# A gated cross-attention block with a LoRA-expert layer: last folds moved to TensorE, last layer in halves, router chain shortened, queues reordered

### Which function is being tuned?

```python
def attention(query, kv, Wq, bq, Wkv, bkv, Wo, bo):       # 32 heads, 8 key/value heads, width 128
    q = (query @ Wq + bq).reshape(B, L, NKV, G, HDIM)     # G = 4
    k_, v_ = jnp.split(kv @ Wkv + bkv, 2, axis=-1)        # 1601 keys
    scores = jnp.einsum('blkgd,bmkd->bkglm', q, k) * scale
    attn = jax.nn.softmax(scores, axis=-1)
    o = jnp.einsum('bkglm,bmkd->blkgd', attn, v).reshape(B, L, NHEAD * HDIM)
    return o @ Wo + bo

def ffn(x, W_base, b_base, W_router, A_stack, B_stack):   # 512 -> 512, 8 experts of rank 16, top 2
    probs = jax.nn.softmax(xf @ W_router.T, axis=-1)
    topk_p, topk_i = jax.lax.top_k(probs, 2)
    topk_p = topk_p / jnp.sum(topk_p, axis=-1, keepdims=True)
    combine = jnp.sum(one_hot(topk_i, 8) * topk_p[..., None], axis=1)
    h = jnp.einsum('nd,erd->ner', xf, A_stack) * combine[..., None]
    return xf @ W_base.T + b_base + jnp.einsum('ner,eor->no', h, B_stack) * 2.0

x = x + tanh(g_xattn) * attention(layernorm(x), ctx, ...)
x = x + tanh(g_ffn) * ffn(layernorm(x), ...)
```

### What does the change do?

In the last group, the maximum is folded over the partitions by four TensorE transposes, one VectorE reduction and four more transposes instead of VectorE's transposes and small steps; the sums of groups 6 and 7 are folded in that way too, and group 7's fold is issued ahead of its last value products. Group 7's normalisation and split go in halves of 256 columns. The gated base bias (`tgbb`) is made before the last normalisation; the addition that uses it (`f_x1b`) now waits for the normalised `xn`. The router's chain after the exponential has five VectorE operations instead of seven. The base layer's fourth product now precedes the hidden layer's transpose, and base layer, last output operation and store each go in two halves of 256 columns. Group 7's first `Wo` half is split before its `p_lo`, and the last `keep_warm` has 26 products instead of 42. Beside this, the fixed orders of all four compute engines' queues are rewritten from the start to the end (some 400 lines of the diff, of which a few are shown).

```diff
 # sync
-        sp.wait_ge(f_fin, 1)
-        sp.dma_start(out, f_o[:, :]).then_inc(f_st, 16)
+        for i in range(2):
+            half = slice(i * DM // 2, (i + 1) * DM // 2)
+            sp.wait_ge(f_fin, i + 1)
+            sp.dma_start(out[:, half], f_o[:, half]).then_inc(f_st, 16)
 # gpsimd
+        split_wo(g + 1, 0)
         for kt in range(0, 13):
             p_lo(g + 1, kt)
-        for i in range(0, 2):
-            split_wo(g + 1, i)
+        split_wo(g + 1, 1)
...
+        pool.wait_ge(f_xn_s, 1)
         pool.wait_ge(f_bias, 1)
         pool.wait_ge(o_add, KVH)
         pool.tensor_tensor(f_x1b[:, :], acc[:, :], tgbb[:, :], ALU.add).then_inc(f_x1b_s, 1)
 # scalar, end
+        inverse_rows(g)
         o_hi(g)
-        inverse_rows(g + 1)
-        o_hi(g + 1)
+        for k in range(0, 2):
+            last_inverse(k)
+        for k in range(0, 2):
+            last_o_hi(k)
 # vector
+        def row_max(g):
+            dve.wait_ge(mt_mm, 1)
+            dve.tensor_reduce(mrow[:, :], bank(B_M).rearrange("p (h n) -> p h n", h=GQ), AX.X, ALU.max)\
+               .then_inc(mr_s, 1)
...
+        def last_normalise(i):
+            half = halves_of_q(i)
+            dve.wait_ge(pv_mm, KT * KVH)
+            dve.wait_ge(rc_s, 2 + i)
+            dve.tensor_tensor(q_nat[:, half], pv_bank(KVH - 1)[:, half], rrow[:, half], ALU.mult).then_inc(on_s, 1)
+
+        def last_o_lo(i):
+            half = halves_of_q(i)
+            dve.wait_ge(o_hi_s, KVH + i)
+            dve.scalar_tensor_tensor(oT[1][:, half], q_nat[:, half], bv[:, KVH - 1:KVH],
+                                     f32(oT[0][:, half]), ALU.add, ALU.subtract).then_inc(o_split, 1)
...
-        max_flip(g + 1)
-        max_quadrant(g + 1)
-        max_halves(g + 1)
-        max_quarters(g + 1)
-        max_spread(g + 1)
+        row_max(g + 1)
...
+        row_inverse(g)
+        for kt in range(10, 13):
+            running_sum(g + 1, kt)
         normalise(g)
-        for kt in range(11, 13):
-            running_sum(g + 1, kt)
+        row_inverse(g + 1)
         o_lo(g)
-        row_inverse(g + 1)
-        normalise(g + 1)
-        o_lo(g + 1)
+        gated_base()
+        for k in range(0, 2):
+            last_normalise(k)
+        for k in range(0, 2):
+            last_o_lo(k)
         accumulate(g)
         accumulate(g + 1)
-        dve.tensor_scalar(tgbb[:, :], bb[:, :], tg[:, 1:2], None, ALU.mult).then_inc(f_bias, 1)
...
-        step(dve.tensor_scalar(sm[:, 2:3], sm[:, 1:2], 1.0 / LORA_SCALE, 1.0 / LORA_SCALE, ALU.mult, ALU.add))
-        step(dve.reciprocal(sm[:, 34:35], sm[:, 2:3]))
-        step(dve.tensor_tensor(sm[:, 35:36], sm[:, 34:35], sm[:, 1:2], ALU.mult))
+        dve.tensor_scalar(sm[:, 2:3], sm[:, 1:2], 1.0 / LORA_SCALE, 1.0 / LORA_SCALE, ALU.mult, ALU.add)\
+           .then_inc(f_den, 1)
-        dve.tensor_scalar(sm[:, 40:48], iota_e[:, :], sm[:, 32:33], sm[:, 34:35],
-                          ALU.is_equal, ALU.mult).then_inc(f_top1, 1)
-        step(dve.tensor_scalar(sm[:, 48:56], iota_e[:, :], sm[:, 33:34], sm[:, 35:36],
-                               ALU.is_equal, ALU.mult))
-        step(dve.tensor_tensor(sm[:, 56:64], sm[:, 40:48], sm[:, 48:56], ALU.add))
+        dve.tensor_scalar(sm[:, 48:56], iota_e[:, :], sm[:, 33:34], sm[:, 1:2], ALU.is_equal, ALU.mult)\
+           .then_inc(f_second, 1)
+        dve.reciprocal(sm[:, 34:35], sm[:, 2:3]).then_inc(f_den, 1)
+        dve.scalar_tensor_tensor(sm[:, 56:64], iota_e[:, :], sm[:, 32:33], sm[:, 48:56], ALU.is_equal, ALU.add)\
+           .then_inc(f_second, 1)
...
+        for i in range(2):
+            half = slice(i * DM // 2, (i + 1) * DM // 2)
+            dve.wait_ge(f_mm, i + 1)
+            dve.scalar_tensor_tensor(f_o[:, half], base_bank(i), tg[:, 1:2], f_x1b[:, half], ALU.mult, ALU.add)\
+               .then_inc(f_fin, 1)
 # tensor, inside a group: one place of many
-                keys(g + 1, 0)
                 query(g + 1)
-                keys(g + 1, 1)
+                for c in range(0, 2):
+                    keys(g + 1, c)
                 query_transposes(g + 1)
...
 # tensor, the last group
         for kt in range(5, 13):
             scores(g + 1, kt)
-        for kt in range(0, 13):
+        max_transposes(g + 1)
+        values(g, 0)
+        max_spread(g + 1)
+        row_sums(g)
+        for kt in range(1, 13):
             values(g, kt)
-        for kt in range(0, 13):
+        for kt in range(0, 10):
             values(g + 1, kt)
+        inverse_spread(g)
+        values(g + 1, 10)
         row_sums(g + 1)
-        for h in range(0, 2):
-            project(g, h)
+        for kt in range(11, 13):
+            values(g + 1, kt)
         inverse_spread(g + 1)
-        for h in range(2, 4):
+        for h in range(0, 4):
             project(g, h)
         keep_warm(16)
         for h in range(0, 4):
             project(g + 1, h)
-        keep_warm(42)
+        keep_warm(26)
...
-        for k in range(DC - 1):
+        for k in range(DC):
             base_layer(k)
         pe.wait_ge(f_hc_s, 1)
         nc.tensor.transpose(bank(4, P), f_hc[:, :], ident[:, :]).then_inc(f_ht, 1)
-        base_layer(DC - 1)
         pe.wait_ge(f_hT_s, 1)
-        nc.tensor.matmul(bank(2), f_hT[:, :], BT[:, :], start=False, stop=True).then_inc(f_mm, 1)
+        for i in range(2):
+            half = slice(i * DM // 2, (i + 1) * DM // 2)
+            nc.tensor.matmul(base_bank(i), f_hT[:, :], BT[:, half], start=False, stop=True).then_inc(f_mm, 1)
```

More of the change, by code:

```diff
@@ L392, in _ @@
         scaled_bias()
+        for i in range(0, 2):
+            split_wq(1, i)
         clear_score_tail()
-        split_wq(1, 0)
         split_wk(1)
-        split_wq(1, 1)
         for kt in range(0, 2):
@@ L537, in _ @@
             ctx_hi(0, i)
[L538 removed]
+        for i in range(0, 2):
+            ctx_hi(1, i)
+        for k in range(0, 4):
+            first_wq_hi(k)
+        x_hi()
         k_hi(0, 0)
[L540 to L543, removed]
+        for i in range(0, 2):
+            ctx_hi(2, i)
         v_hi(0, 0)
[L545 to L547 removed]
         k_hi(0, 1)
[L549 removed]
+        ctx_hi(3, 0)
+        tanh_gates()
+        ctx_hi(3, 1)
+        v_hi(0, 1)
         q_copy(0)
[L551 to L552 removed]
         q_hi(0)
[L554 to L555 removed]
+        k_hi(0, 2)
+        for kt in range(0, 4):
             evict(0, kt)
[L557 to L561, removed]
+        v_hi(0, 2)
+        evict(0, 4)
         k_hi(0, 3)
[L563 removed]
+        for kt in range(5, 13):
             evict(0, kt)
         v_hi(0, 3)
[L566 to L568 removed]
         q_copy(1)
[L570 to L572 removed]
+        for c in range(0, 2):
+            k_hi(1, c)
+        for b in range(0, 2):
+            exp(0, b)
         q_hi(1)
[L574 to L575 removed]
+        for kt in range(0, 2):
+            p_hi(0, kt)
         exp(0, 2)
[L577 removed]
+        for c in range(2, 4):
+            k_hi(1, c)
+        evict(1, 0)
+        for kt in range(2, 4):
             p_hi(0, kt)
[L579 to L587 removed]
+        for b in range(3, 5):
+            exp(0, b)
+        for kt in range(4, 7):
+            p_hi(0, kt)
+        for kt in range(1, 3):
+            evict(1, kt)
+        exp(0, 5)
+        v_hi(0, 4)
         evict(1, 3)
[L589 to L590 removed]
         for kt in range(7, 9):
@@ L602, in _ @@
             else:
-                p_hi(g - 1, 10)
-                for kt in range(6, 9):
-                    evict(g, kt)
[L606 to L611, removed]
+                for kt in range(10, 12):
+                    p_hi(g - 1, kt)
+                evict(g, 6)
+                v_hi((g + 1) // 2 - 1, 5)
+                evict(g, 7)
+                p_hi(g - 1, 12)
+                for kt in range(8, 11):
+                    evict(g, kt)
+                v_hi((g + 1) // 2 - 1, 6)
+                for kt in range(11, 13):
                     evict(g, kt)
@@ L616, in _ @@
                 q_copy(g + 1)
-                for b in range(0, 3):
+                exp(g, 0)
+                p_hi(g, 0)
+                exp(g, 1)
+                p_hi(g, 1)
+                q_hi(g + 1)
+                for b in range(2, 4):
                     exp(g, b)
+                p_hi(g, 2)
+                k_hi(g + 1, 2)
                 for kt in range(0, 2):
+                    evict(g + 1, kt)
+                p_hi(g, 3)
+                evict(g + 1, 2)
+                for kt in range(4, 6):
                     p_hi(g, kt)
[L621 to L632, removed]
+                for b in range(4, 6):
+                    exp(g, b)
+                for kt in range(6, 9):
                     p_hi(g, kt)
+                exp(g, 6)
+                p_hi(g, 9)
                 for kt in range(3, 5):
                     evict(g + 1, kt)
[L636 to L643, removed]
+                p_hi(g, 10)
+                k_hi(g + 1, 3)
+                p_hi(g, 11)
+                for kt in range(5, 8):
                     evict(g + 1, kt)
```

(103 more changed lines are left out.)

405 lines of the change are left out of this document (206 added, 199 removed).

### What does the profiler show before the change?

One profiled execution on the slowest core, in us unless ns is written; L12 is line 12 of the kernel. 1 busy time (PEld: TensorE's weight loads), 2 busy tenths in 40 slices (PEclk: granted clock), 3 DMA queues, 4 the chain that ended last, 5 costly groups with the idle time before them and its releaser, 6 DMA issues.

```text
span 384.6 us, 7347 instructions; the slowest of 8 cores (383.6 to 384.6 us)
## 1 busy us (share of the span) xinstructions
PE 370.1 (96%) x2025; PEld 318.4 (83%) x2025; DVE 322.0 (84%) x577; ACT 221.9 (58%) x377; POOL 267.5 (70%) x206
## 2 busy tenths in 40 slices
PE   8899999999999999999999999999999999988885
PEld 7899898888888998888888988888888989654672
DVE  1586799999999898789999897799998999899652
ACT  2275529754886366655785366656784468758200
POOL 2503516989699834999799635999799589649910
PEclk9999999999999999999999999999999999998999
DMA  7973030010510150010600231010700300820000
GB/s 175 302 226 110 27 110 29 3 55 2 178 68 3 32 188 27 3 55 3 237 9 2 106 115 28 2 55 2 246 1 3 109 2 1 256 49 1 2 1 27
DMA packets 7720, 27.38 MB, mean 71 GB/s; under 512 B 1152, under 2 KB 3200, under 8 KB 5504
## 3 DMA queue, kind: packets, MB, share of 16 engines
q1 hardware_dynamic: 7680, 26.92, 22.0%
HBM read 26.65 MB, written 0.26 MB: 70 GB/s over the span
## 4 chain that ended last, share of the span: by engine, by line
PE 65%; DVE 17%; issue 10%; ACT 3%; DMA 2%; POOL 1%; SPq 1%; DVEq 1%; ACTq 0%; POOLq 0%
PE psum L1217 21%; PE psum L1218 21%; PE psum L1219 21%; DVE scoresT L850 4%; DVE running_max L773 2%; DMA x_in<-in_x 2%; DVE psum L864 2%; PE psum L1266 1%; ACT pT_hi L521 1%; DVE v_lo L761 1%; ACT scoresT L505 1%; POOL pT_lo L366 1%; DVE swapped_row L808 1%; DVE psum L794 1%; DVE ctx_lo L733 1%
## 5 line engine op out<-in xcount | busy, mean ns | idle before, releaser
L366 POOL TENSOR_TENSOR pT_lo<-scoresT,pT_hi 128x512 fp32r<-128x512 f32 (+1 forms) x104 | 132.1, 1297 | 61.8 <-ACT pT_hi L521 61.8
L490 ACT ACTIVATE scoresT<-psum 128x512 f32<-128x512 f32 (+1 forms) x104 | 61.1, 595 | 44.4 <-PE psum L1219 38.1
L773 DVE TENSOR_TENSOR running_max<-psum,running_max 128x512 f32<-128x512 f32 (+1 forms) x88 | 60.2, 685 | 8.9 <-ACT scoresT L490 7.1
L505 ACT ACTIVATE scoresT<-scoresT 128x1024 f32<-128x1024 f32 (+1 forms) x64 | 55.9, 895 | 17.7 <-DVE scoresT L850 17.7
L850 DVE TENSOR_TENSOR scoresT<-scoresT,psum 128x1024 f32<-128x1024 f32 (+1 forms) x64 | 62.9, 1013 | 0.8
L864 DVE TENSOR_TENSOR psum<-psum,scoresT 128x512 f32<-128x512 f32 x88 | 61.0, 693 | 2.6
L521 ACT ACTIVATE pT_hi<-scoresT 128x512 fp32r<-128x512 f32 (+1 forms) x104 | 61.2, 623 | 2.3 <-PE psum L1219 2.0
L1217 PE MATMUL psum<-wv_hi,ctx_lo 128*128 128x256 f32 (+1 forms) x208 | 58.3, 280 | 0.0
L1218 PE MATMUL psum<-wv_lo,ctx_hi 128*128 128x256 f32 (+1 forms) x208 | 58.1, 279 | 0.0
L1219 PE MATMUL psum<-wv_hi,ctx_hi 128*128 128x256 f32 (+1 forms) x208 | 58.0, 279 | 0.0
L1217 PE MATMUL psum<-pT_hi,v_lo 128*128 128x512 f32 (+1 forms) x104 | 42.4, 408 | 4.0 <-POOL pT_lo L366 4.0
(11 more groups left out here) (140 smaller groups left out, 718.3 us busy)
## 6 DMA issues: line engine op xcount, KB each, us to landing
wq_raw<-in_Wq SPq DMA_DIRECT2D x8, 1024.0 KB, 8.1
wo_raw<-in_Wo SPq DMA_DIRECT2D x7, 1024.0 KB, 7.3
wk_raw<-in_Wk SPq DMA_DIRECT2D x8, 256.0 KB, 2.9
wv_raw<-in_Wv SPq DMA_DIRECT2D x4, 512.0 KB, 3.6
ctx_raw<-in_ctxT SPq DMA_DIRECT2D x4, 402.0 KB, 10.1
last_wo_raw<-in_Wo SPq DMA_DIRECT2D x1, 1024.0 KB, 6.8
WbT<-in_WbT SPq DMA_DIRECT2D x1, 1024.0 KB, 9.9
ctx_raw<-in_ctxT SPq DMA_DIRECT2D x4, 201.0 KB, 5.2
```

Of the source, the lines that this page charges most:

```text
L366: pool.tensor_tensor(lo[0:n, :], sT[0:n, kt, :], f32(hi[0:n, :]), ALU.subtract)\
L490: act.activation(sT[0:n, kt, :], bank(kt % S_RING)[0:n, :], ACT.Copy).then_inc(s_ev, 1)
L505: act.activation(part, part, ACT.Exp).then_inc(ex_s, 1)
L773: dve.tensor_tensor(rmax[0:n, :], bank(kt % S_RING)[0:n, :], so_far, ALU.max).then_inc(mx_s, 1)
```

### How long did it take before?

| what | value |
|---|---|
| time, median of 3 runs | 386.56 us (386.07 to 386.58) |
| the profiled execution's own time, and its span | 386.15 us, 384.6 us (cores 383.6 to 384.6) |
| busy share: TensorE, its weight load, VectorE, ScalarE, GpSimd | 96%, 83%, 84%, 58%, 70% |
| TensorE busy between 20 and 320 us (sum over the windows) | 298.8 of 300 us |
| TensorE busy in 340-350, 350-360, 360-370, 370-385 us | 8.23, 7.67, 9.51, 9.93 us |
| VectorE busy in 340-350, 350-360 us | 10.00, 9.57 us |
| granted clock in 340-350 us, in the other windows | 0.83, 1.00 |
| largest TensorE waits in total | 4.0 us (10 times) for `pT_lo`, 1.9 us at the start for `ident`, 1.2 us for `ctx_lo` |
| last score product of group 7 ends | 333.3 us |
| first VectorE operation of the router, end of the last before the hidden layer's transpose | 376.12 us, 379.12 us |
| transpose of the hidden layer; its copy by ScalarE | 379.26 us; 379.66 to 379.94 us |
| the base layer's last product; the experts' product | from 379.56, from 380.42 us (0.86 and 0.87 us on the chain of waits) |
| the output's last VectorE operation | 381.46 us, 0.75 us |

### Did it help?

Run time stayed within half a per cent, down by 0.44%.

| | before | changed |
|---|---|---|
| time, median of 6 runs | 386.26 us (386.07 to 386.58) | 384.4 us (383.52 to 386.18) |
| ratio, 95% interval | | 0.9956 (0.9943 to 0.9969) |
| profiled execution: its time, its span | 386.15, 384.6 us | 386.18, 384.6 us |
| the profiled execution's spans, core by core | 384.2 384.4 383.7 384.6 383.9 383.8 383.6 383.6 | 380.1 380.8 380.4 384.6 380.6 381.0 381.7 379.4 |

The kernel became faster by 0.44%, 1.9 us in the medians, where 4.8 us were forecast. Seven of eight cores finish 1.9 to 4.2 us sooner than before; one does not. In the six runs of the changed kernel the slowest core was at 382.0 to 384.6 us, each time 1.4 to 5.2 us later than the same run's fastest, and it was core 0, 1, 2 or 3, not always the same; before, the cores lay within 1.0 us in the profile. The time is that of the slowest.

The account below looks back on a forecast made before the run. TensorE was taken as the limit between 20 and 320 us, so the gain had to come from the last 50 us, a chain over all engines. 2.2 + 1.4 + 1.1 + 0.8 = 5.5, less 0.7: 386.6 - 4.8 = 381.8 us (379.6 to 384.6).

Parts of the forecast that it names:

- The failed step: Between 20 and 320 us: TensorE, 298.8 of 300 us busy, is the limit; reordered queues win about 1 us or lose more.
- The fold of the maximum through TensorE: Last group: folding the maximum by TensorE transposes starts and ends GpSimd's 13 `pT_lo` about 2.2 us earlier, still taking 16.3 us.
- The step from the last value product to the projection: Last group: 6.5 us before; group 6's projection and 16 warm products leave about 5.1 us, giving 1.4 us.
- Gated bias and `xn`: Last group: gated bias leaves the chain, 0.3 us; `xn` no longer runs together with GpSimd's addition, 0.8 us.
- Router, base layer and halved output: Kernel's end: router chain mostly hidden behind base layer, copy and experts' product 0.4 us sooner; halved output operation another 0.4 us.
- the two half stores: Kernel's end: the store halved, counted as zero gain.
- The 0.7 us taken off: Deduction of 0.7 us for TensorE's wait for the last running maximum, pushing back group 6's values, and for its falling clock.
- The way to the other side: Reordered queues: six groups each get a TensorE wait of about 1 us for `pT_lo` or running maximum; 387.8 us, slower 0.04.

### Why was the prediction wrong: the last group held, the start had no term?

**The main cause.** The change makes the end 4.4 to 5.2 us shorter on every core, and gives a good part of it back at the start, on whichever core is unlucky. In its new queue orders ScalarE's tanh of the gates and VectorE's gated residual stand ahead of the first query's copy and bias. They wait for the gates and the rows of `bo`, which are loaded behind all of the context. On the profiled slowest core the gate load landed at 29.3 us; ScalarE stood 3.5 us for it, TensorE 3.0 us for the copy of q, its granted clock then fell to 0.83 between 30 and 40 us, which cost 1.2 us more (65.9 us from the first query's copy to group 2's, on the other cores 64.3 to 64.7), and that core reached group 2's query at 96.5 us instead of 92.3 and ended at 384.6 us, as before the change, while the core on which the load was in time ended at 379.4 us. With only these two operations put back behind the first query the kernel took 382.67 us instead of 384.4, with the slowest core at 380.4 to 381.2 us over four runs instead of 382.0 to 384.6 us over six. With only these two moved forward in the kernel before, that one went from 386.2 to 387.0 us (ratio 1.0021, 1.0002 to 1.004).

Between 25.8 and 29.3 us ScalarE did nothing on that core, and VectorE stood 3.5 us too (for `bo`); the context part behind the tanh then ran without a wait of its own. The Trainium skill, page Perfetto Trace Analysis, section Tensor Engine Instruction (MATMUL, LD_WEIGHTS), says that ScalarE, VectorE and GpSimd work strictly first in, first out; by that rule one late half-kilobyte holds everything behind it, and the trace agrees.

**The failed step** is the one that came first: between 20 and 320 us TensorE is the limit, "so the reordered queues can win about 1 us there, and lose more", and then the sum had no term for it at all. Its terms came from the last 50 us alone. The runs put two terms in that place. The start costs 1.7 us of the 2.6 us by which the time missed the forecast (384.4 against 382.67 us with the two operations put back behind the first query), and the rest of its new order next to nothing: with the two put back, group 2's query starts at 90.9 to 92.6 us, before the change at 91.4 to 92.3. The reordered loop costs 0.9 us on each of the eight cores: from group 2's query to group 6's it takes 171.3 to 171.4 us instead of 170.4 to 170.6, and with the order of before put into the loop it was 170.4 to 170.6 us again. In the times the loop's share is 0.7 us, less firmly: the last 50 us of the change alone, with the old start and loop, took 381.8, 382.0 and 383.4 us in the three executions that its ratio uses, the changed kernel with the two operations put back 381.99 to 382.77. That 1.7 and 0.9 add up to just 2.6 is in part luck: one is a difference of times and one a stretch of the traces, the forecast started from 386.6 us where the kernel before measured 386.3, and the end gave 5.1 us on the profiled core where 4.8 were left in the forecast. What waits more in the loop are score products on the running maximum (1.0 us on the profiled core) and key products on `k_lo` (0.8 us); no run took these waits away one by one.

**The range** of 379.6 to 384.6 us held the measured 384.4 by 0.2 us only. What was overlooked is that the time is a maximum over eight cores, and that a queue behind a load draws a landing time anew on each. In the profiled executions the median of the eight cores went from 383.9 to 380.7 us, 3.2 us better, and the slowest stayed at 384.6.

**The terms of the end, one by one**, on the profiled core. The fold of the maximum through TensorE was to bring `pT_lo` forward by 2.2 us: 1.85 us. GpSimd's 13 operations were to take 16.3 us still: 16.35. The step from the last value product to the projection was to fall by 1.4 us: 1.6 (6.48 to 4.85). As forecast, group 6's projection and the warm products end it, since TensorE has no idle time there; but it was close, for the first half of the split was ready at 367.4 us, 0.3 us before TensorE came to it, as ScalarE's `o_hi` waited 2.2 us until group 6's projection released its buffer. Gated bias and `xn` were to give 1.1 us: the projection's start to the transposes of `xn` went from 7.89 to 6.82 us, 1.07. Router, base layer and halved output were to give 0.8 us: from those transposes to the end of the last output operation 8.39 before and 7.98 us after, 0.4, and the two half stores, counted as zero, another 0.27 us. Together, less 0.1 us by which the 13 operations took longer, 5.1 us where 5.5 were added up; the terms that were sized too high are the fold (by 0.35 us) and the router part. The last 50 us of the change alone, on the orders of before, gave 382.7 us (382.0 over the three executions that the ratio uses) against 386.2 (ratio 0.9907, 0.9885 to 0.9930).

**The 0.7 us taken off** for the clock and for TensorE's wait were right in kind, though on the profiled core they cost nothing beyond the terms above. TensorE now stands 2.0 to 2.1 us for the last running maximum on every core, and on four of eight cores the granted clock then falls (0.83 to 0.92 between 330 and 340 us). The windows of the changed kernel (us, busy of each engine with instruction counts, granted clock, DMA), core 0 and core 7:

```profile
core 0: us, PE busy (x) PEld busy (x) DVE busy (x) ACT busy (x) POOL busy (x), PEclk, DMA share, GB/s
330.00:340.00 10.00, 7.72 (x31) 5.26 (x30) 7.27 (x12) 5.19 (x11) 6.69 (x5) 0.83 0.74 204
...
core 7: us, PE busy (x) PEld busy (x) DVE busy (x) ACT busy (x) POOL busy (x), PEclk, DMA share, GB/s
330.00:340.00 10.00, 7.57 (x38) 5.13 (x37) 7.84 (x13) 5.81 (x12) 6.58 (x5) 1.00 0.58 193
```

Cores with a clock below 1.00 there need 45.0 to 45.2 us from the last running maximum to the end, the others 44.4 to 44.6: 0.6 us.

**The way to the other side** that the prediction named, a new wait in each of six groups, was the right kind of danger at about a quarter of its size (0.9 us over the four groups of that stretch, some 0.2 us each instead of 1), and the larger wait was not looked for: it came once, at the start, and only on some cores.

### What carries over to other kernels?

When a hand-made queue order is changed, read the start as well as the part that the change is named after: list what each engine has ahead of the first operation on the critical path, and when the load of each lands on every core, not on one. An operation whose result is wanted late (here after the first projection) belongs behind the first critical one, since a load's landing varies from core to core and the slowest core is the time. An order of one engine is only good with the orders of the others: half of the new orders with half of the old took 386.3 us (old start alone) and 391.3 us (old start and loop), where the kernels before and after take 386.2 and 384.4.

### What did the runs show of the hardware that was not expected?

- A load of 0.5 KB issued at 13 us, behind some 5 MB of others, took 10.7 us to land on core 7 and 16.2 us on core 3 of one execution (9.7 to 16.2 over the eight cores); in the profiled execution before the change it was 10.0 us on core 7, 11.7 us on core 3 and 10.0 to 13.9 over the eight. Issuing it earlier moved the wait to the loads behind it, and the kernel took 386.7 us.
- VectorE's full-width tensor-scalar operation on SBUF took 1.42 us while GpSimd's addition ran beside it, and 0.55 us once that addition started 0.3 us after it; GpSimd's addition took 1.28 and 1.26 us. With the two operations put back, two VectorE subtractions of SBUF operands (128x790) took 1.76 and 2.64 us on core 0, where GpSimd's split of a weight had begun at 31.76 us, and 0.98 and 1.27 us on core 1, where it began at 32.81; that fits the same cause, and no run separates it. The Trainium skill, page GPSIMD Engine Reference, section Key points, says that GpSimd shares its SBUF interfaces with VectorE and that they contend when VectorE is in a two-port mode or has two SBUF inputs; the trace agrees in that VectorE took 0.87 us longer beside GpSimd (GpSimd 0.02 us); in which of these two cases the tensor-scalar operation was, no run here shows.
- After TensorE had stood 2.1 us for the last running maximum on core 0, its products from 336.1 us on took 0.61 to 0.63 us instead of 0.40 for 512 columns, for some 3 us; the granted clock was 1.00 (2.4 GHz) up to 336 us and 0.50 (1.2 GHz) from 337 to 339 us. Cores 3, 4, 5 and 7 stood 2.0 us too and kept 1.00. In the kernel before, where GpSimd's `pT_lo` paced the products then, the same dip cost nothing: 49.6 to 49.7 us from the last running maximum to the end on the three cores that had it, 49.5 to 49.7 on the five that had not.
